# Pairing scores of one head with maxima of the other on the two row tiles, with a rearranged unit change

## The chip, the cores and the metric

The kernel runs on 1 core of one Trainium2 chip. The metric is the device time of one execution in microseconds; the time of a kernel is the median of its runs. Engines are called by the profile's names: PE (TensorE matmul), PEld (TensorE weight load), DVE (VectorE), ACT (ScalarE), POOL (GpSimd), SP (SyncE).

## The reference

A cross attention layer and a mixture of experts, both with residuals, on x of 1024 x 128 and a context of 6404 x 128 (float32):

```python
Q = (query @ w_q.T).reshape(b, sq, 16, 8).transpose(0, 2, 1, 3)      # query = layernorm(x)
K = (key @ w_k.T).reshape(b, sk, 16, 8).transpose(0, 2, 1, 3)        # key = value = ctx_1024
V = (value @ w_v.T).reshape(b, sk, 16, 8).transpose(0, 2, 1, 3)
scores = jnp.einsum('bhqd,bhkd->bhqk', Q, K) / math.sqrt(8) + alibi_bias
attn = jax.nn.softmax(scores, axis=-1)
x = x + jnp.einsum('bhqk,bhkd->bqhd', attn, V).reshape(b, sq, 128) @ w_o.T + b_o
...
x = x + experts(layernorm(x))      # 64 experts, top 3, capacity 64, gelu
```

The bias is a slope of the head times (key position - query position), so a softmax over 6404 keys needs the true maximum of each row.

## The kernel before, in words

**Units.** The attention is cut into 16 units (`UNIT`, `NU`): two halves of 512 queries times eight pairs of heads. Each unit is worked through twice. Pass A finds the row maxima: 52 steps (13 chunks of 494 keys times 4 tiles of 128 queries, `a_step`, L794 to L818), each of two matmuls, one per head of the pair, into two neighbouring PSUM banks (0 and 1, or 2 and 3), and one DVE reduction over both (`step`, L670). Pass B computes the scores transposed, one tile `kt` of 128 keys times 512 queries at a time (51 tiles), again one matmul per head (`scores`, L828 to L843). ACT takes the exponential of each head's tile (`exps`, L603), and `pv` (L845 to L859) multiplies the probabilities with the values, with the sum of each row as a ninth column.

**Row tiles.** A head has at most 64 contraction rows: head 0 lies on partitions 0 to 63, head 1 on 64 to 127, in `keys` and in `queries`. So a matmul takes half of the array's rows (64*128 in the profile), and the two heads' matmuls stand on different row tiles. `pv` uses column tiles of 32 (128*32 in the profile), four of them.

**Slots.** PE runs pass B of unit u beside pass A of unit u + 1. An order written out in a loop (L896 on) gives each slot of PE: the four-tile group `pv` of scores some slots back (`b_slot`), the two score matmuls of tile j (`scores`), then the two maxima matmuls of step i (`a_step`). Slot 51 of a unit has no scores. In the text, slot j means scores of tile j; pass A is four slots ahead (`SHIFT`), so its step 0 of the next unit falls in slot 48.

**What sets the order around the change.** Pass A's banks come free by `s_a_free` (DVE has reduced the step two before). Scores go round a ring of three banks, 4 to 6 (`ring_bank`, L780): a score matmul waits until ACT has taken the exponential of the entry three places earlier. So head 1 of tile j waits for the exponential of head 0 of tile j - 1. Two more things per unit take a place in the ring: the transposed maxima and the summed result. At the **unit change**, in this order:

- After step 51, DVE reduces the chunk maxima and splits them into two parts (`max_columns`, L675 to L683). PE transposes them with four transposes in slot 50 (`max_transpose`, L826), and ACT copies the two rows per head into `queries` (`max_rows`, L615), after all exponentials of the old unit and before those of the new one. The first scores of the new unit wait for it (`s_mrow`).
- The last `pv` of the old unit is in slot 5 of the new one. ACT copies bank 7 out (`copy_sums`, L609, after the exponentials of tile 4), and the first `pv` of the new unit, in slot 6, waits for that copy (`s_acc`), since it writes bank 7.
- In slot 8, between scores and maxima, four matmuls with a constant `fold` as moving operand (`fold_sums`, L874) transpose the copied sums to queries on partitions and add the two key parities in one go, 128 x 64 each. DVE then takes the reciprocal of the row sums and multiplies (`normalise`, L691 and L696), which frees the ring's bank (`s_acc_free`).

The last unit (`LAST`) has its pass B alone, with two tiles' scores at a time and exponentials over two banks (L598).

Of the kernel before, what the change touches and what calls it, by code (L numbers as in the profile page):

```python
# [15 lines left out]
P = 128  # L16
# [4 lines left out]
KT = 51  # L21
# [59 lines left out]

LAST = NU - 1
# [33 lines left out]
def constants():  # L116
# [30 lines left out]
    for h in range(2):  # L147
# [13 lines left out]
    fold = np.zeros((P, HALF), np.float32)  # L161
    fold[np.arange(P), np.arange(P) % HALF] = 1.0
# [7 lines left out]
        "c_fold": fold,  # L170
# [30 lines left out]
def build(nc, a, out):  # L201
    with ExitStack() as ctx:
# [28 lines left out]
        fold = sb("fold", [P, HALF])  # L231
# [27 lines left out]
        s_fold_c = sem("s_fold_c")  # L259
# [71 lines left out]
        with kctx:  # L331
# [128 lines left out]
            def _(pool):  # L460
# [11 lines left out]
                pool.dma_start(fold[:], a["c_fold"]).then_inc(s_fold_c, 16)  # L472
# [55 lines left out]
            def _(act):  # L528
# [100 lines left out]
            def _(dve):  # L629
# [56 lines left out]
                def normalise(u):  # L686
                    s, pair = UNIT[u]
                    ps = bank(sums_bank(u), QT * HALF).rearrange("q (t h v) -> q t h v", t=QT, h=2)
                    dve.wait_ge(s_folded, u + 1)
                    r = recip[:].rearrange("q (t h) -> q t h", t=QT)  # L690
                    dve.reciprocal(r, ps[:, :, :, DK]).then_inc(s_recip, 1)  # L691
                    dve.wait_ge(s_recip, u + 1)
# [3 lines left out]
                    dve.tensor_tensor(dst[:, pair, s], ps[:, :, :, 0:DK],  # L696
                                      recip[:].rearrange("q (t h o) -> q t h o", t=QT, o=1)
                                      .broadcast_to([P, QT, 2, DK]), ALU.mult).then_inc(s_acc_free, 1)
# [15 lines left out]
            def _(pe):  # L714
# [77 lines left out]
                def a_step(u, i):  # L792
# [16 lines left out]
                    b = (n % 2) * 2  # L809
# [4 lines left out]
                    for h in range(2):  # L814
                        r = slice(h * HALF, (h + 1) * HALF)
                        m = pe.matmul(bank(b + h, AW), queries[qb][r, t * P:(t + 1) * P], keys[kb][r, k0:k0 + AW],  # L816
                                      start=True, stop=True)
                    m.then_inc(s_a, 1)  # L818
# [10 lines left out]
                def scores(u, kt):  # L829
# [9 lines left out]
                    for h in range(2):  # L839
                        r = slice(h * HALF, (h + 1) * HALF)  # L840
# [20 lines left out]
                def fold_sums(u):  # L861
                    if u == 0:
                        pe.wait_ge(s_fold_c, 16)
# [505 lines left out]
```

## Time and profile before

| What | Value |
|---|---|
| Median of 3 runs | 1314.04 us (1311.91 to 1317.1) |
| Profiled execution: own time | 1319.42 us |
| Its span | 1317.4 us |
| PE busy | 1227.4 us, 93% |
| DVE busy | 1078.0 us, 82% (832 reductions of L670: 979.0 us) |
| ACT busy | 988.8 us, 75% (1530 exponentials of L603: 830.6 us) |
| Mean granted TensorE clock | 0.964 |

The attention fills the span from about 20 us to 1144 us; the experts and the result take the rest. A matmul's end in the profile is modelled, so a busy PE doesn't say that it streams at its peak: the time of a slot is read from the starts of the weight loads, which are recorded. A row of the timeline can merge several instructions of a kind (x2, x8), and then its start is that of the first and its length reaches to the end of the last.

### The profile page before, as it was taken

What the parts mean: (1) busy time and instruction counts of PE and PEld (TensorE: products, weight loads), DVE (VectorE), ACT (ScalarE), POOL (GpSimd) and SP (SyncE); (2) the same over time, 40 slices, a digit from 0 to 9 for tenths busy, and PEclk for the clock granted to TensorE, in tenths of its full rate; (3) what the DMA queues carried; (4) which work ended last, traced back from release to release, by engine and by line L of the source; (5) the groups of instructions that cost most, each with busy time, mean ns of one, the idle gap of its engine ahead of it and who ended that gap; (6) DMA issues with size and microseconds to landing.
All of it is one profiled execution on the core that took longest, in us unless ns stands there. A gap on an engine that the chain in (4) does not pass through costs nothing. (4 is left out here: it accounts for less than half of the span.)

```text
span 1317.4 us, 26569 instructions
## 1 busy us (share of the span) xinstructions
PE 1227.4 (93%) x11076; PEld 517.0 (39%) x11077; DVE 1078.0 (82%) x1161; ACT 988.8 (75%) x1770; POOL 121.3 (9%) x121
## 2 busy tenths in 40 slices
PE   7999999999999999999999999999999999742994
PEld 2444333333333333333333333333333334330663
DVE  5998999999999999999999999999999990150444
ACT  3448888888888888888888888888888889720442
POOL 8322000000000000000000000000000000015232
PEclk9998999999999999999999999999999999955997
DMA  4444160000000000000000000000000000241793
GB/s 154 168 152 102 69 184 33 35 24 34 24 34 24 34 25 34 25 33 26 32 26 32 26 32 27 31 27 31 28 30 28 16 1 1 73 161 51 264 379 121
DMA packets 41543, 86.60 MB, mean 66 GB/s; under 512 B 3996, under 2 KB 14307, under 8 KB 40164
## 3 DMA queue, kind: packets, MB, share of 16 engines
q1 hardware_dynamic: 38112, 78.22, 16.7%
q0 software_dynamic: 3312, 6.69, 2.1%
q8 instruction: 87, 1.43, 0.4%
q14 instruction: 32, 0.26, 0.1%
HBM read 70.09 MB, written 17.03 MB: 66 GB/s over the span
## 5 line engine op out<-in xcount | busy, mean ns | idle before, releaser
L670 DVE TENSOR_REDUCE chunk_max<-psum 128x2 f32<-128x988 f32 x832 | 979.0, 1185 | 66.8 <-PE psum L816 39.8
L603 ACT ACTIVATE probs<-psum 128x512 f32<-128x512 f32 x1530 | 830.6, 595 | 137.2 <-PE psum L842 112.1
L857 PE MATMUL psum<-probs,vstage 128*32 128x256 f32 x6528 | 525.6, 391 | 6.4 <-POOL vstage L464 4.9
L842 PE MATMUL psum<-queries,keys 64*128 64x512 f32 x1632 | 414.6, 497 | 2.4 <-ACT queries L615 1.3
L816 PE MATMUL psum<-keys,queries 64*128 64x494 f32 x1664 | 341.4, 396 | 2.6 <-DVE chunk_max L670 2.6
L842 PEld LDWEIGHTS psum<-queries,keys 64*128 64x128 f32 x1632 | 161.1, 184 | 333.0 <-ACT probs L603 290.0
L857 PEld LDWEIGHTS psum<-probs,vstage 128*32 128x32 f32 x6528 | 134.1, 108 | 287.9 <-ACT probs L603 257.7
L816 PEld LDWEIGHTS psum<-keys,queries 64*128 64x128 f32 x1664 | 166.4, 188 | 29.6 <-issue 17.9
L464 POOL COPY vstage<-values 128x816 f32<-128x816 f32 x16 | 13.8, 867 | 903.3 <-PE psum L857 896.2
L1101 ACT ACTIVATE vstage<-psum 128x512 f32<-128x512 f32 x32 | 17.5, 595 | 83.5 <-PE psum L1295 50.1
L1202 DVE COPY vstage<-psum 128x128 f32<-128x128 f32 x32 | 9.2, 291 | 53.7 <-PE psum L1295 28.3
L691 DVE RECIPROCAL recip<-psum 128x8 f32<-128x8 f32 x16 | 3.2, 198 | 56.4 <-PE psum L874 56.4
L598 ACT ACTIVATE probs<-psum 128x1024 f32<-128x1024 f32 x51 | 47.4, 1211 | 2.4 <-PE psum L842 2.1
L1065 POOL DMA_INDIRECT x_slots_d<-probs x24 | 23.8, 991 | 153.4 <-DVE probs L1179 146.4
L1071 POOL DMA_INDIRECT y_tokens_d<-vstage,values x32 | 31.3, 980 | 63.3 <-DVE vstage L1218 58.4
L1286 PE MATMUL psum<-ident,values 128*128 128x128 f32 x32 | 7.9, 326 | 26.0 <-DMA values<-x_slots_d 25.6
L1107 ACT ACTIVATE vstage<-vstage 128x512 f32<-128x512 f32 x32 | 20.1, 630 | 11.2 <-PE psum L1316 11.2
L1208 DVE TENSOR_TENSOR vstage<-psum,b_t 128x512 f32<-128x512 f32 x32 | 20.6, 686 | 6.8 <-PE psum L1305 6.8
L541 ACT ACTIVATE heads_out<-psum,blend 128x512 fp32r<-128x512 f32 (+1 forms) x13 | 10.0, 770 | 20.5 <-PE psum L730 20.5
L729 PE MATMUL psum<-w_pre,acc_copy 128*128 128x512 f32 (+1 forms) x26 | 17.2, 750 | 6.8 <-ACT queries L533 6.8
L1305 PEld LDWEIGHTS psum<-ident,vstage 128*128 128x128 f32 x128 | 16.7, 210 | 12.3 <-issue 12.3
L615 ACT ACTIVATE queries<-psum 2x512 fp32r<-2x512 f32 x32 | 18.9, 589 | 2.7 <-PE psum L826 2.0
(140 smaller groups left out, 458.8 us busy)
## 6 DMA issues: line engine op xcount, KB each, us to landing
w_late<-in_w SPq DMA_DIRECT2D x34, 512.0 KB, 10.5
w_pre<-in_w SPq DMA_DIRECT2D x30, 512.0 KB, 10.8
keys<-k_d SPq DMA_DIRECT2D x60, 128.0 KB
keys<-k_d SPq DMA_DIRECT2D x60, 120.0 KB
keys<-k_d SPq DMA_DIRECT2D x60, 96.0 KB
keys<-k_d SPq DMA_DIRECT2D x60, 64.0 KB
k_d<-probs SPq DMA_DIRECT2D x4, 768.0 KB, 4.6
x_slots_d<-heads_out POOLq DMA_DIRECT2D x1, 2064.0 KB, 15.2
```

Of the source, the lines that this page charges most:

```text
L598: act.activation(probs[:, o:o + 2 * QH], bank(WIDE_BANKS[kt % 3], 2 * QH), ACT.Exp).then_inc(s_exp, 1)
L603: act.activation(p_slot(u, kt, h), bank(4 + ring_score(u, kt, h) % SBANKS), ACT.Exp).then_inc(s_exp, 1)
L615: act.activation(queries[u % 3][r, :], bank(4 + ring_maxima(u) % SBANKS)[r, :], ACT.Copy).then_inc(s_mrow, 1)
L670: dve.tensor_reduce(chunk_max[:, o:o + 2], src[:, :, 0:AW], AX.X, ALU.max).then_inc(s_a_free, 1)
L816: m = pe.matmul(bank(b + h, AW), queries[qb][r, t * P:(t + 1) * P], keys[kb][r, k0:k0 + AW], start=True, stop=True)
L842: pe.matmul(bank(b), keys[u % 2][r, kt * P:(kt + 1) * P], queries[u % 3][r, :], start=True, stop=True).then_inc(s_s, 1)
L857: m = pe.matmul(bank(7)[g * 32:(g + 1) * 32, q], staged[:, u % 2, kt, h, :], p_slot(u, kt, h)[:, q], start=(n == 0), stop=(half == 1 and k ...
L1065: pool.indirect_dma_start(out=x_slots_d, out_offset=bass.IndirectOffsetOnAxis(ap=to_slot[:, c:c + 1], axis=0), in_=xk[k][:, t * (D + 1):(t ...
L1071: pool.indirect_dma_start(out=y_tokens_d, out_offset=bass.IndirectOffsetOnAxis(ap=x_in[p % (2 * XRING)][:, D:D + 1].bitcast(U32), axis=0), ...
L1101: act.activation(h_rows[p % 2], bank(2 + p % 2), ACT.Copy).then_inc(s_h, 1)
L1107: act.activation(h_gelu[p % 2], h_cols[p % 2], ACT.Gelu).then_inc(s_gelu, 1)
L1208: dve.tensor_tensor(h_cols[p % 2].rearrange("h (c e s) -> h c e s", c=HC, e=2), bank(4 + p % 2).rearrange("h (c e s) -> h c e s", c=HC, e= ...
```

## The change

Four edits, all in the attention.

1. **Pairing.** Where a slot has scores and a maxima step (slots 0 to 50 of units 0 to 14, but for the last three slots of unit 14), PE now issues scores of head 0, maxima of head 1, maxima of head 0, scores of head 1 (`scores_and_step`). Before it was scores of both heads, then maxima of both.
2. **Maxima at the unit change.** PE's transposes come one slot earlier, in slot 49, and ACT copies their rows before the exponentials of tile 50. The ring gives the maxima the place ahead of tile 50's scores.
3. **First `pv` of a unit.** In slot 6, `pv(u, 0)` comes behind the slot's scores and maxima.
4. **Summed result.** The four matmuls with `fold` become four transposes with `ident`, 128 x 128 each, behind the maxima of slot 8 (`turn_sums`); DVE adds the two parities with one more reduction, from PSUM into `sums`, and takes reciprocal and product from there. The reduction frees the bank. The constant `fold` and its load are gone.

```diff
 def ring_score(u, kt, h):
-    return ring_base(u) + 2 * kt + h + (1 if u and kt > FOLD_AT else 0)
+    return ring_base(u) + 2 * kt + h + (1 if u and kt > FOLD_AT else 0) + (1 if kt == KT - 1 else 0)
 def ring_maxima(u):
-    return ring_base(u) - 1
+    return ring_score(u - 1, KT - 1, 0) - 1 if u else 0
...
+                max_rows(0)
+                copy_values(NCHUNK - 1)
                 for u in range(NU):
-                    max_rows(u)
-                    if u == 0:
-                        copy_values(NCHUNK - 1)
                     for kt in range(KT):
+                        if kt == KT - 1 and u < LAST:
+                            max_rows(u + 1)
                         exps(u, kt)
...
-                    ps = bank(sums_bank(u), QT * HALF).rearrange("q (t h v) -> q t h v", t=QT, h=2)
+                    ps = bank(sums_bank(u)).rearrange("q (t b h v) -> q t h v b", t=QT, b=2, h=2)
+                    both = sums[:].rearrange("q (t h v) -> q t h v", t=QT, h=2)
                     dve.wait_ge(s_folded, u + 1)
+                    if u:
+                        dve.wait_ge(s_recip, 2 * u)
+                    dve.tensor_reduce(both, ps[:, :, :, 0:DK + 1, :], AX.X, ALU.add).then_inc(s_acc_free, 1)
...
+                def scores_and_step(u, kt, ua, i):
+
+                    if kt == 0:
+                        pe.wait_ge(s_mrow, 2 * (u + 1))
+                    score_head(u, kt, 0)
+                    a_waits(ua, i)
+                    a_head(ua, i, 1)
+                    a_head(ua, i, 0).then_inc(s_a, 1)
+                    score_head(u, kt, 1)
...
-                        m = pe.matmul(bank(b, HALF, t * HALF), acc_copy[:, t * P:(t + 1) * P], fold[:],
-                                      start=True, stop=True)
+                        m = pe.transpose(bank(b, P, t * P), acc_copy[:, t * P:(t + 1) * P], ident[:])
...
                 def b_slot(u, j):
                     if u and j < 6:
                         pv(u - 1, HALVES - 6 + j)
-                    elif u < NU and j >= 6:
+                    elif j > 6:
                         pv(u, j - 6)
-                    if u < NU and j < KT:
-                        scores(u, j)
+                def b_rest(u, j):
+                    if j == 6:
+                        pv(u, 0)
                     if u and j == FOLD_AT:
-                        fold_sums(u - 1)
+                        turn_sums(u - 1)
...
-                    if u and i == 2 and u <= NU:
+                    if 1 <= u <= NU and i == 1:
                         max_transpose(u - 1)
```

**The order on PE, a plain slot.** First before, then changed. In each row stand the line, what is written and read with buffer numbers, and what is waited for; psum<-queries,keys is a score matmul, psum<-keys,queries a maxima matmul, psum<-probs,vstage is `pv`.

```order
L842 MATMUL psum<-queries2,keys0 128x512 [waits s_exp] x2
L816 MATMUL psum<-keys1,queries0 128x494 [waits s_a_free]
L816 MATMUL psum<-keys1,queries0 128x494
L857 MATMUL psum<-probs,vstage 32x256 [waits s_exp]
L857 MATMUL psum<-probs,vstage 32x256 x3
```

```order
L852 MATMUL psum<-queries2,keys0 128x512 [waits s_exp]
L819 MATMUL psum<-keys1,queries0 128x494 [waits s_a_free]
L819 MATMUL psum<-keys1,queries0 128x494
L852 MATMUL psum<-queries2,keys0 128x512 [waits s_exp]
L877 MATMUL psum<-probs,vstage 32x256 [waits s_exp]
L877 MATMUL psum<-probs,vstage 32x256 x3
```

The second score matmul has moved behind both maxima matmuls; the wait for the maxima's banks now stands on the second matmul of the slot.

**The order on PE at the unit change, slots 50 to 0 before, slots 49 to 0 changed.** psum<-ident,max_cols are the transposes of the maxima.

```order
L842 MATMUL psum<-queries1,keys1 128x512 [waits s_exp] x2
L816 MATMUL psum<-keys1,queries0 128x494 [waits s_a_free]
L816 MATMUL psum<-keys1,queries0 128x494
L826 MATMUL psum<-ident,max_cols 128x128 [waits s_mx,s_exp]
L826 MATMUL psum<-ident,max_cols 128x128 x3
L857 MATMUL psum<-probs,vstage 32x256 [waits s_exp]
L857 MATMUL psum<-probs,vstage 32x256 x3
L816 MATMUL psum<-keys1,queries0 128x494 [waits s_a_free]
L816 MATMUL psum<-keys1,queries0 128x494
L857 MATMUL psum<-probs,vstage 32x256 [waits s_exp]
L857 MATMUL psum<-probs,vstage 32x256 x3
L842 MATMUL psum<-queries2,keys0 128x512 [waits s_exp,s_mrow]
```

```order
L833 MATMUL psum<-ident,max_cols 128x128 [waits s_mx,s_exp]
L833 MATMUL psum<-ident,max_cols 128x128 x3
L877 MATMUL psum<-probs,vstage 32x256 [waits s_exp]
L877 MATMUL psum<-probs,vstage 32x256 x3
L852 MATMUL psum<-queries1,keys1 128x512 [waits s_exp]
L819 MATMUL psum<-keys1,queries0 128x494 [waits s_a_free]
L819 MATMUL psum<-keys1,queries0 128x494
L852 MATMUL psum<-queries1,keys1 128x512 [waits s_exp]
...
L852 MATMUL psum<-queries2,keys0 128x512 [waits s_mrow]
```

The transposes now stand ahead of a whole slot with scores; the first scores of the new unit still wait for the copied rows.

**The order on PE in slots 6 to 8, before and changed.** psum<-fold,acc_copy and psum<-ident,acc_copy treat the copied sums.

```order
L857 MATMUL psum<-probs,vstage 32x256 [waits s_acc,s_vst,s_exp]
L857 MATMUL psum<-probs,vstage 32x256 x3
L842 MATMUL psum<-queries2,keys0 128x512 [waits s_exp] x2
L816 MATMUL psum<-keys1,queries0 128x494 [waits s_a_free]
...
L842 MATMUL psum<-queries2,keys0 128x512 [waits s_exp] x2
L874 MATMUL psum<-fold,acc_copy 128x64 [waits s_acc,s_exp]
L874 MATMUL psum<-fold,acc_copy 128x64 x3
L816 MATMUL psum<-keys1,queries0 128x494 [waits s_a_free]
```

```order
L852 MATMUL psum<-queries2,keys0 128x512 [waits s_exp] x2
L819 MATMUL psum<-keys1,queries0 128x494 [waits s_a_free]
L819 MATMUL psum<-keys1,queries0 128x494
L852 MATMUL psum<-queries2,keys0 128x512 [waits s_exp]
L877 MATMUL psum<-probs,vstage 32x256 [waits s_acc,s_vst,s_exp]
L877 MATMUL psum<-probs,vstage 32x256 x3
L877 MATMUL psum<-probs,vstage 32x256 [waits s_exp]
L877 MATMUL psum<-probs,vstage 32x256 x3
L852 MATMUL psum<-queries2,keys0 128x512 [waits s_exp]
...
L892 MATMUL psum<-ident,acc_copy 128x128 [waits s_acc,s_exp]
L892 MATMUL psum<-ident,acc_copy 128x128 x3
```

In the changed order the first row joins the second score of slot 5 with the first of slot 6; two `pv` groups stand together, and the transposes of the sums lie behind a whole slot's scores and maxima.

## Rows read from the trace of the kernel before

**Rows 1.** Timeline (start, length in us, idle before, releaser), plain slots of unit 6.

```profile
529.09 0.19 PEld L842 LDWEIGHTS psum<-queries,keys 64*128 64x128 f32 x2 [0.41 <-ACT probs L603]
529.20 0.19 PEld L816 LDWEIGHTS psum<-keys,queries 64*128 64x128 f32 x2
529.69 0.60 ACT L603 ACTIVATE probs<-psum 128x512 f32<-128x512 f32 x1 [0.20 <-PE psum L842]
529.74 0.16 PEld L857 LDWEIGHTS psum<-probs,vstage 128*32 128x32 f32 x8 [0.35 <-ACT probs L603]
529.86 1.19 DVE L670 TENSOR_REDUCE chunk_max<-psum 128x2 f32<-128x988 f32 x1
530.31 0.21 PEld L842 LDWEIGHTS psum<-queries,keys 64*128 64x128 f32 x2 [0.41 <-ACT probs L603]
530.98 0.16 PEld L857 LDWEIGHTS psum<-probs,vstage 128*32 128x32 f32 x8 [0.35 <-ACT probs L603]
531.55 0.18 PEld L842 LDWEIGHTS psum<-queries,keys 64*128 64x128 f32 x2 [0.41 <-ACT probs L603]
```

**Rows 2.** The same view, a slot in which the second score matmul came late.

```profile
545.10 0.50 PEld L842 LDWEIGHTS psum<-queries,keys 64*128 64x128 f32 x2 [0.41 <-issue]
545.42 0.29 PEld L816 LDWEIGHTS psum<-keys,queries 64*128 64x128 f32 x2
```

**Rows 3.** The same view, slot 8 of unit 6 with the fold, and DVE behind it.

```profile
505.76 0.19 PEld L842 LDWEIGHTS psum<-queries,keys 64*128 64x128 f32 x2 [0.41 <-ACT probs L603]
507.77 1.19 DVE L670 TENSOR_REDUCE chunk_max<-psum 128x2 f32<-128x988 f32 x1 [1.28 <-PE psum L816]
508.23 0.19 PEld L842 LDWEIGHTS psum<-queries,keys 64*128 64x128 f32 x2 [0.41 <-issue]
508.87 0.20 DVE L691 RECIPROCAL recip<-psum 128x8 f32<-128x8 f32 x1
509.25 1.18 DVE L670 TENSOR_REDUCE chunk_max<-psum 128x2 f32<-128x988 f32 x1
```

**Rows 4.** The same view, the unit change into unit 6 (slots 49 to 0).

```profile
491.31 0.20 PEld L842 LDWEIGHTS psum<-queries,keys 64*128 64x128 f32 x2 [0.41 <-ACT probs L603]
492.76 0.19 PEld L816 LDWEIGHTS psum<-keys,queries 64*128 64x128 f32 x2
493.79 0.16 PEld L857 LDWEIGHTS psum<-probs,vstage 128*32 128x32 f32 x8 [0.17 <-ACT probs L603]
494.25 1.20 ACT L615 ACTIVATE queries<-psum 2x512 fp32r<-2x512 f32 x2
494.36 0.19 PEld L816 LDWEIGHTS psum<-keys,queries 64*128 64x128 f32 x2 [0.41 <-issue]
494.79 0.16 PEld L857 LDWEIGHTS psum<-probs,vstage 128*32 128x32 f32 x8 [0.24 <-issue]
495.51 0.18 PEld L842 LDWEIGHTS psum<-queries,keys 64*128 64x128 f32 x2 [0.56 <-ACT queries L615]
```

**Rows 5.** The same view, slots 5 to 7 of unit 6 with the copy of the sums.

```profile
501.62 0.23 PEld L842 LDWEIGHTS psum<-queries,keys 64*128 64x128 f32 x2 [0.41 <-ACT probs L603]
502.46 1.11 ACT L603 ACTIVATE probs<-psum 128x512 f32<-128x512 f32 x2
503.30 0.19 PEld L842 LDWEIGHTS psum<-queries,keys 64*128 64x128 f32 x2 [0.41 <-ACT probs L603]
504.53 0.20 PEld L842 LDWEIGHTS psum<-queries,keys 64*128 64x128 f32 x2 [0.41 <-ACT probs L603]
```

**Rows 6.** The same view, the last unit's pass B, alone on PE.

```profile
1090.46 0.30 PEld L842 LDWEIGHTS psum<-queries,keys 64*128 64x128 f32 x4 [1.75 <-ACT queries L615]
1091.12 1.02 PEld L857 LDWEIGHTS psum<-probs,vstage 128*32 128x32 f32 x24 [0.37 <-issue]
1092.56 0.30 PEld L842 LDWEIGHTS psum<-queries,keys 64*128 64x128 f32 x4 [0.41 <-ACT probs L598]
1093.22 0.79 PEld L857 LDWEIGHTS psum<-probs,vstage 128*32 128x32 f32 x14 [0.36 <-ACT probs L598]
```

More of the change, by code:

```diff
@@ L230, in build @@
         ident = sb("ident", [P, P])
-        fold = sb("fold", [P, HALF])
+        sums = sb("sums", [P, QT * 2 * (DK + 1)])
         stats = sb("stats", [P, 9 * TILES])
@@ L695, in normalise @@
                     dst = heads_out[:].rearrange("q (s t g h d) -> q g s t h d", s=SQ // QH, t=QT, g=PAIRS_H, d=DK)
-                    dve.tensor_tensor(dst[:, pair, s], ps[:, :, :, 0:DK],
+                    dve.tensor_tensor(dst[:, pair, s], both[:, :, :, 0:DK],
                                       recip[:].rearrange("q (t h o) -> q t h o", t=QT, o=1)
-                                      .broadcast_to([P, QT, 2, DK]), ALU.mult).then_inc(s_acc_free, 1)
+                                      .broadcast_to([P, QT, 2, DK]), ALU.mult).then_inc(s_recip, 1)
                 for u in range(NU):
@@ L813, in a_step, with a_head @@
                         pe.wait_ge(s_a_free, n - 1)
-                    for h in range(2):
-                        r = slice(h * HALF, (h + 1) * HALF)
-                        m = pe.matmul(bank(b + h, AW), queries[qb][r, t * P:(t + 1) * P], keys[kb][r, k0:k0 + AW],
-                                      start=True, stop=True)
-                    m.then_inc(s_a, 1)
+                def a_head(u, i, h):
+                    c, t = divmod(i, QT)
+                    r, k0 = slice(h * HALF, (h + 1) * HALF), chunk_at(c)
+                    return pe.matmul(bank((u * STEPS + i) % 2 * 2 + h, AW), queries[u % 3][r, t * P:(t + 1) * P],
+                                     keys[u % 2][r, k0:k0 + AW], start=True, stop=True)
+                def a_step(u, i):
+                    a_waits(u, i)
+                    a_head(u, i, 0)
+                    a_head(u, i, 1).then_inc(s_a, 1)
                 def max_transpose(u):
@@ L839, in scores, with score_head @@
                     for h in range(2):
-                        r = slice(h * HALF, (h + 1) * HALF)
-                        b = WIDE_BANKS[kt % 3] + h if u == LAST else ring_bank(ring_score(u, kt, h))
-                        pe.matmul(bank(b), keys[u % 2][r, kt * P:(kt + 1) * P],
-                                  queries[u % 3][r, :], start=True, stop=True).then_inc(s_s, 1)
+                        score_head(u, kt, h)
+                def score_head(u, kt, h):
+                    r = slice(h * HALF, (h + 1) * HALF)
+                    b = WIDE_BANKS[kt % 3] + h if u == LAST else ring_bank(ring_score(u, kt, h))
+                    pe.matmul(bank(b), keys[u % 2][r, kt * P:(kt + 1) * P],
+                              queries[u % 3][r, :], start=True, stop=True).then_inc(s_s, 1)
+                def scores_and_step(u, kt, ua, i):
[6 more added lines that the diff above has]
+                    score_head(u, kt, 1)
                 def pv(u, n):
@@ L919, in _ @@
                     if b == FOLD_AT // 2:
-                        fold_sums(LAST - 1)
-                fold_sums(LAST)
+                        turn_sums(LAST - 1)
+                turn_sums(LAST)
         w_late = sb("w_late", [P, WLATE * WC])
```

32 lines of the change are left out of this document (16 added, 16 removed).

## The prediction

> **What bounds the kernel now.** I read the table of busy shares first: PE 93%, DVE 82%, ACT 75%. Then I read the timeline of plain slots by the starts of PE's weight loads. From slot 9 to slot 39 of unit 6, 30 slots take 545.10 - 508.23 = 36.87 us, 1.229 us each [rows 2, 3]. A slot is a chain on PE alone: from the scores' load to that of `pv` 0.65 us (529.09 to 529.74), from there to the next scores 0.57 us (529.74 to 530.31) [rows 1]. DVE needs 1.19 us per slot here, but where it is late it starts the next operation after 1.10 us (507.77 to 508.87) [rows 3], so it follows PE. In some slots ACT holds PE a little: the exponential of head 0 starts at 529.69, lasts 0.60 us and ends at 530.29; the next scores load at 530.31, the pair's two loads stand further apart (0.21 us in all against 0.19), and that slot takes 0.67 us to its `pv` instead of 0.65 [rows 1]. This is the ring: head 1 waits for head 0 of the tile before.
>
> Then I read the unit change, where slots are longer than 1.23 us: slot 8 takes 508.23 - 505.76 = 2.47 us [rows 3], slots 49 to 0 take 495.51 - 491.31 = 4.20 us [rows 4], and slot 5 takes 503.30 - 501.62 = 1.68 us [rows 5].
>
> **The change part by part.** The numbers are for one unit; units 1 to 14 have them all, so times 14.
>
> *Summed result.* In slot 8 the fold costs 2.47 - 1.23 = 1.24 us [rows 3]. Four transposes of the same shape are priced by those of the maxima: from the maxima's load to `pv` 493.79 - 492.76 = 1.03 us [rows 4], in a plain slot 529.74 - 529.20 = 0.54 us [rows 1], so they add 0.49 us. The gain is 1.24 - 0.49 = 0.75 us, 14 x 0.75 = **10.5 us**. DVE gets one more reduction: 144 elements per partition, between the 0.20 us of a reciprocal of 8 [rows 3] and the 1.19 us of 988 elements; a straight line between them gives 0.34 us. `normalise` then takes 0.38 (508.87 to 509.25) + 0.34 = 0.72 us [rows 3]. Its cover: slot 9 comes 1.23 + 0.49 us after slot 8, so its maxima are ready 0.49 us later than in a plain row of slots, and after a reduction DVE is free after 1.10 us: 1.10 + 0.72 against 1.72, 0.1 us late, which it makes up in one slot (1.10 against 1.23). Without that cover the 0.34 us would count, 4.8 us in 14 units. The ring's bank is freed by the reduction, ahead of reciprocal and product, so tile 10 waits no longer for it. The `fold` constant's load at the start costs and gains nothing: nothing waits for it until the first fold.
>
> *Maxima at the unit change.* Now slots 49 to 0 take 4.20 us [rows 4]. After the change: slot 49 with transposes 1.23 + 0.49, slot 50 1.23, slot 51 without scores 494.79 - 493.79 = 1.00 us [rows 4], in all 3.95, a gain of 0.25 us: 0.15 us is the first scores' wait for ACT's copy (494.79 + 0.57 = 495.36 against 495.51), the rest a wait of slot 50's maxima for DVE, which was behind after the unit's maxima; the earlier transposes cover it. 14 x 0.25 = **3.5 us**. What is queued behind: ACT's two copies, 1.20 us [rows 4], now delay the exponentials of tile 50. ACT begins slot 49's exponentials 0.60 us after its scores (529.09 to 529.69) [rows 1], so both and the copies end near 0.6 + 1.1 + 1.2 = 2.9 us; slot 50's are ready at 1.72 + 0.6 = 2.3 us, so they come 0.6 us late and end near 4.0 us. Slot 51 has none, and the new unit's first ones are due at 3.95 + 0.6 us: covered.
>
> *The last change, into unit 15.* No maxima are left on PE, and scores of the last unit start at 1090.46 [rows 6]. The copy of the rows now runs ahead of tile 50's exponentials, but the second burst needs these. The gain lies between the 0.25 us of the other changes and the 1.20 us of the copies; I take **1.0 us**. The fold there and the one at the end lose four of eight weight loads, the added reduction gives 0.34 us back at the very end: 0.5 us gain at most, 0.3 loss at least, taken as 0.
>
> *The first `pv` of a unit.* ACT's copy of the sums delays it, and slots 5 and 6 take 504.53 - 501.62 = 2.91 us for two slots' 2.46 [rows 5]. Now the scores of slot 6 go first, but head 1 of tile 6 needs the exponential of head 0 of tile 5, which is queued behind the copy: it starts at 502.46 and lasts 0.60, so that score loads near 503.1. From a pair's load to `pv` takes 494.79 - 494.36 = 0.43 us [rows 4], so `pv` comes at 503.53; three groups and the change to scores take 1092.56 - 1091.12 = 1.44 us [rows 6], one 0.57, so two take 1.01 and slot 7 starts at 504.54. It was 504.53: **0**. The wait moves from the `pv` to the second score.
>
> *Pairing.* Each slot has the same four matmuls, two on each row tile. (a) The second score now comes a pair later, 0.3 us, so ACT's hold in plain slots goes: the 0.02 us of held slots, and the one of 0.3 us in rows 2, of which units 1, 6 and 11 have one each: **0.9 us**. (b) Maxima of head 1 need their bank 0.34 us earlier: DVE's reduction starts at 529.86 and ends at 531.05, while the slot after next starts at 531.55 [rows 1]: 0.5 us to spare. (c) The first pair now holds 512 and 494 columns, the second 494 and 512. In rows 2 the maxima's first load stands behind the late second score (545.42 after 545.10), though its own row tile was free: PE issues in order. So the second pair starts when the longer one is through, and the slot ends like four score matmuls of 512 columns: 1093.22 - 1092.56 = 0.66 us to `pv` [rows 6], against 0.65 without a hold and 0.67 with one [rows 1]. With 0.66 in all 762 mixed slots the mean stays as it is: **0**; with 0.65 it would be 762 x 0.01 = 7 us less. I take 0, since rows 2 show order.
>
> The Trainium skill, TensorE: Matmul & The Clock Gate, Part 3 "The mechanism", says that matmuls keep program order in start and in end. That speaks against pairing unlike lengths; by it the term is 0, and if tiles ran freely the sum would be 7 us lower. Rows 2 agree as to starts; no row here shows ends of unlike neighbours.
>
> Sum: 10.5 + 3.5 + 1.0 + 0.9 = 15.9 us. The profiled execution, 1319.42 us, would take 1303.5; the median of the runs shown lies 5.4 us lower, at 1314.04, so I forecast **1298 us**.
>
> **The rivals.** *The waits go too, lower.* If tile 5's exponentials come early enough, the 0.45 us of slots 5 and 6 goes as well (14 x 0.45 = 6.3 us), and with free row tiles another 7: 1298 - 6 to 13 = 1285 to 1292. For it: two scores' groups and two `pv` groups now stand together; a lone `pv` group takes 0.57, one among three 0.48 [rows 1, 6]. Against it: the copy on ACT stays where it was. The Trainium skill, TensorEngine Tiling (Array Packing), "Key Properties", says that a change of tiling mode drains the engine; the new order has two such changes fewer per unit, which counts only if ACT isn't waited for.
>
> *Mixed pairs overlap less, slower.* Place: between the scores' load and `pv`, in 762 slots. Nothing in the trace shows a score and a maxima matmul side by side from the start. A second pair of matmuls costs 0.66 - 0.43 = 0.23 us [rows 4, 6], so with no overlap a slot gains two such pieces, 0.46 us, and the time is 1298 + 350 = 1648 us. It decides from 15.9 / 762 = 0.021 us a slot, a tenth of one pair; at a fifth, 0.046 us, the time is 1333 us. Against it: heads already run side by side from different tiles, loads and banks, and the hardware sees the same two row tiles.
>
> *Given back at the unit change, no change.* If the copies on ACT (1.20 us) aren't covered and PE waits 0.6 us for tile 50, and DVE's 0.34 us are felt, 0.94 x 14 = 13 us return: 1311 us.
>
> **How the numbers follow.** A measurement of this kernel can tell about 0.5% from no change, 6.6 us. Forecast case, 1292 to 1306 (the upper end keeps the fold's 10.5 us alone, 1303.5, and 2.6 us for the spread of runs): 0.66. Lower rival: 0.16. Given back: 0.08. Slower: 0.10. The range from 1286 to 1306 holds the first and most of the second. Faster 0.82, same 0.08, slower 0.10.
>
> **What would show it.** The transposes of the sums stand in slot 8, and slot 8 to 9 falls from 2.47 to about 1.72 us; slots 49 to 0 fall from 4.20 to 3.95; slots 5 and 6 stay near 2.9, with the wait now on a score; plain slots stay at 1.23 with 0.66 to `pv` and no late loads. The forecast is wrong if plain slots move by more than 0.01 us, or if a new wait for ACT or DVE stands at the change.

## The result, and the profile after

| Kernel | Median | Runs | Ratio to before, 95% interval |
|---|---|---|---|
| before | 1315.63 us | 6, 1311.91 to 1320.01 | |
| changed | 1295.01 us | 6, 1294.41 to 1305.44 | 0.9861, 0.9820 to 0.9902 |

The change makes the kernel faster by 20.6 us, 1.4%, and the interval of the ratio lies below 1; the forecast was 1298 us, the range 1286 to 1306. The profiled execution of the changed kernel took 1294.41 us, its span is 1292.4 us (before: 1319.42 and 1317.4).

From the page of the changed kernel: the busy shares, the costliest group of DVE, and the new reduction (group | busy us, mean ns of one | idle us before it).

```profile
PE 1206.1 (93%) x11012; PEld 501.6 (39%) x11013; DVE 1082.9 (84%) x1177; ACT 987.0 (76%) x1770; POOL 121.0 (9%) x120
...
L667 DVE TENSOR_REDUCE chunk_max<-psum 128x2 f32<-128x988 f32 x832 | 979.0, 1186 | 39.5 <-PE psum L819 14.7
L690 DVE TENSOR_REDUCE sums<-psum 128x72 f32<-128x144 f32 x16 | 4.8, 299 | 53.9 <-PE psum L892 53.9
```

The picture is the old one: PE is busy for 93% of the span, and DVE (979.0 us of maxima, as before) follows it. The 16 new reductions take 0.30 us each (L690).

The timeline of the changed kernel (start, length in us, idle before, releaser): slots 5 to 7 and slot 8 of unit 6, plain slots, the change into unit 7, the last change. L852 is the scores' line (before L842), L819 that of the maxima (L816), L877 `pv` (L857), L892 the transposes of the sums, L833 those of the maxima.

```profile
488.44 0.18 PEld L852 LDWEIGHTS psum<-queries,keys 64*128 64x128 f32 x1 [0.41 <-ACT probs L599]
488.80 0.60 ACT L605 ACTIVATE acc_copy<-psum 128x512 f32<-128x512 f32 x1
489.23 0.19 PEld L819 LDWEIGHTS psum<-keys,queries 64*128 64x128 f32 x2
489.28 2.08 ACT L599 ACTIVATE probs<-psum 128x512 f32<-128x512 f32 x4
489.94 0.18 PEld L852 LDWEIGHTS psum<-queries,keys 64*128 64x128 f32 x1 [0.53 <-ACT probs L599]
491.37 0.18 PEld L852 LDWEIGHTS psum<-queries,keys 64*128 64x128 f32 x1 [0.41 <-ACT probs L599]
...
492.60 0.18 PEld L852 LDWEIGHTS psum<-queries,keys 64*128 64x128 f32 x1 [0.41 <-ACT probs L599]
493.25 0.42 PEld L892 LDWEIGHTS psum<-ident,acc_copy 128*128 128x128 f32 x4 [0.35 <-ACT probs L599]
493.84 0.16 PEld L877 LDWEIGHTS psum<-probs,vstage 128*32 128x32 f32 x8 [0.17 <-ACT probs L599]
494.41 0.18 PEld L852 LDWEIGHTS psum<-queries,keys 64*128 64x128 f32 x1 [0.41 <-ACT probs L599]
494.46 0.30 DVE L690 TENSOR_REDUCE sums<-psum 128x72 f32<-128x144 f32 x1
...
515.19 0.18 PEld L852 LDWEIGHTS psum<-queries,keys 64*128 64x128 f32 x1 [0.41 <-ACT probs L599]
515.19 0.29 PEld L819 LDWEIGHTS psum<-keys,queries 64*128 64x128 f32 x2
515.30 0.19 PEld L852 LDWEIGHTS psum<-queries,keys 64*128 64x128 f32 x1
515.84 0.16 PEld L877 LDWEIGHTS psum<-probs,vstage 128*32 128x32 f32 x8 [0.35 <-ACT probs L599]
516.41 0.18 PEld L852 LDWEIGHTS psum<-queries,keys 64*128 64x128 f32 x1 [0.41 <-ACT probs L599]
...
543.45 0.18 PEld L852 LDWEIGHTS psum<-queries,keys 64*128 64x128 f32 x1 [0.41 <-ACT probs L599]
544.11 0.42 PEld L833 LDWEIGHTS psum<-ident,max_cols 128*128 128x128 f32 x4 [0.36 <-ACT probs L599]
545.09 1.20 ACT L611 ACTIVATE queries<-psum 2x512 fp32r<-2x512 f32 x2
...
547.47 0.18 PEld L852 LDWEIGHTS psum<-queries,keys 64*128 64x128 f32 x1 [0.41 <-issue]
...
1063.24 0.42 PEld L852 LDWEIGHTS psum<-queries,keys 64*128 64x128 f32 x2 [0.41 <-issue]
1064.93 1.20 ACT L611 ACTIVATE queries<-psum 2x512 fp32r<-2x512 f32 x2
1065.56 0.16 PEld L877 LDWEIGHTS psum<-probs,vstage 128*32 128x32 f32 x8 [0.24 <-issue]
1066.18 0.30 PEld L852 LDWEIGHTS psum<-queries,keys 64*128 64x128 f32 x4 [0.47 <-ACT queries L611]
```

- **Plain slot** [rows 1]: a score and a maxima load start together (515.19), the other two by 515.30; `pv` stands 0.65 us after the scores, the next slot at 1.22 us. ACT's hold is gone, which in rows 1 stood in one slot in two. Of the three long holds, the one of rows 2 among them, about 0.08 us each is left: these slots took 0.95 to 0.96 us to `pv` before and take 0.73 to 0.74.
- **Slot 8** [rows 3]: 494.41 - 492.60 = 1.81 us for 2.47. The transposes stand where the next `pv` would, and push it by 493.84 - 493.25 = 0.59 us.
- **Unit change** [rows 4]: 547.47 - 543.45 = 4.02 us for 4.20. ACT's copies (545.09, 1.20 us) end 1.2 us ahead of the new unit's first scores, which wait for nothing ("issue").
- **Slots 5 to 7** [rows 5]: 491.37 - 488.44 = 2.93 us for 2.91. The wait has moved: the load at 489.94 is slot 6's second score, which waits for the exponential that ACT begins after the copy (488.80 + 0.60). Slot 6's maxima (489.23) stand ahead of it.
- **Last change** [rows 6]: 1066.18 - 1063.24 = 2.94 us, where 4.20 us stood before.

The next table has the same for the kernels that follow: differences of weight loads' starts, in us, as means over units 2 to 13. A plain slot is a fortieth of the way from slot 9 to slot 49; "units 2 to 13" is the time from unit 2's first scores to unit 14's; the last column is slot 49 of unit 14 to unit 15.

| Kernel | plain slot | scores to `pv` | slots 5 to 7 | slot 8 to 9 | 49 to 50 | 50 to 0 | units 2 to 13 | last change |
|---|---|---|---|---|---|---|---|---|
| before | 1.230 | 0.662 | 2.897 | 2.462 | 1.240 | 2.960 | 793.38 | 4.20 |
| changed | 1.224 | 0.654 | 2.929 | 1.808 | 1.806 | 2.211 | 780.11 | 2.94 |
| e1, old pairs | 1.230 | 0.662 | 3.152 | 1.808 | 1.814 | 2.215 | 786.37 | 2.94 |
| e2, new pairs alone | 1.224 | 0.655 | 2.893 | 2.259 | 1.220 | 3.017 | 787.77 | 4.20 |
| e3, last two exchanged | 1.224 | 0.655 | 2.930 | 1.808 | 1.806 | 2.211 | 780.09 | 2.94 |
| e4, same tile next | 1.226 | 0.657 | 2.926 | 1.813 | 1.812 | 2.208 | 781.65 | 2.94 |
| e5, first `pv` in front | 1.224 | 0.654 | 2.899 | 1.808 | 1.806 | 2.211 | 779.70 | 2.94 |
| e7, sums copied by DVE | 1.223 | 0.654 | 2.612 | 1.807 | 1.806 | 2.212 | 775.98 | 2.94 |
| e8, copy between | 1.224 | 0.654 | 2.764 | 1.808 | 1.806 | 2.212 | 778.03 | 2.94 |

**Where the 25.0 us between the two profiled executions went.** From the start of unit 1's scores to unit 15's it is 925.59 us before and 908.87 after: 16.7 us. Term by term, per unit: slot 8 -0.654, slots 5 to 7 +0.03, all other slots but the unit change -0.30 (slots 9 to 49 from 49.213 to 48.945 = -0.268, slots 0 to 5 from 6.112 to 6.081 = -0.031). That is -0.92 x 14 = -12.9. Slots 49 to 0 went from 4.200 to 4.017 = -0.183, and 13 of the 14 such changes lie in this stretch (the one into unit 1 lies in unit 0): -2.4. The last change gives -1.26, in all -16.6.

The rest lies elsewhere: unit 0's scores start at 93.40 for 98.48 (-5.1), unit 0 itself takes 2.5 us less, and from unit 15 to the end it is 0.7 us less. Of the 2.5 us, the edits made 0.43, from slot 9 of unit 0 on (53.39 to 52.96, with pairs and one unit change). The 5.1 us, the other 2.0 and the 0.7 are of the size by which executions of one kernel differ, as the last pair of experiments shows, and no edit is needed to explain them.

### The profile page after: what moved, and what is told of

Its sections match the earlier page's. It is cut to its first block and busy times, and to the rows that moved or that the text cites. A ratio compares the mean times of both kernels' runs of the same rounds, so it can differ in the third digit from the quotient of the medians.

```text
span 1292.4 us, 26471 instructions
## 1 busy us (share of the span) xinstructions
PE 1206.1 (93%) x11012; PEld 501.6 (39%) x11013; DVE 1082.9 (84%) x1177; ACT 987.0 (76%) x1770; POOL 121.0 (9%) x120
## 3 DMA queue, kind: packets, MB, share of 16 engines
q1 hardware_dynamic: 38112, 78.22, 17.1%
## 5 line engine op out<-in xcount | busy, mean ns | idle before, releaser
L667 DVE TENSOR_REDUCE chunk_max<-psum 128x2 f32<-128x988 f32 x832 | 979.0, 1186 | 39.5 <-PE psum L819 14.7
L852 PE MATMUL psum<-queries,keys 64*128 64x512 f32 x1632 | 577.3, 448 | 3.2 <-ACT probs L599 3.2
L819 PE MATMUL psum<-keys,queries 64*128 64x494 f32 x1664 | 576.3, 441 | 1.6 <-DVE chunk_max L667 1.5
L877 PE MATMUL psum<-probs,vstage 128*32 128x256 f32 x6528 | 521.6, 390 | 1.5 <-ACT acc_copy L605 1.5
L852 PEld LDWEIGHTS psum<-queries,keys 64*128 64x128 f32 x1632 | 239.1, 185 | 333.0 <-ACT probs L599 305.2
L819 PEld LDWEIGHTS psum<-keys,queries 64*128 64x128 f32 x1664 | 233.7, 185 | 27.2 <-issue 15.8
L877 PEld LDWEIGHTS psum<-probs,vstage 128*32 128x32 f32 x6528 | 135.1, 108 | 278.2 <-ACT probs L599 234.1
L1127 ACT ACTIVATE vstage<-psum 128x512 f32<-128x512 f32 x32 | 17.5, 595 | 83.3 <-PE psum L1321 50.1
L1228 DVE COPY vstage<-psum 128x128 f32<-128x128 f32 x32 | 9.3, 292 | 53.5 <-PE psum L1321 28.1
L690 DVE TENSOR_REDUCE sums<-psum 128x72 f32<-128x144 f32 x16 | 4.8, 299 | 53.9 <-PE psum L892 53.9
L1234 DVE TENSOR_TENSOR vstage<-psum,b_t 128x512 f32<-128x512 f32 x32 | 20.6, 686 | 6.8 <-PE psum L1331 6.8
L1331 PEld LDWEIGHTS psum<-ident,vstage 128*128 128x128 f32 x128 | 16.7, 210 | 12.3 <-issue 12.3
L1244 DVE COPY vstage<-psum 128x128 f32<-128x128 f32 x32 | 9.3, 292 | 13.5 <-PE psum L1342 13.5
```

Of the source, the lines that this page charges most:

```text
L667: dve.tensor_reduce(chunk_max[:, o:o + 2], src[:, :, 0:AW], AX.X, ALU.max).then_inc(s_a_free, 1)
L819: return pe.matmul(bank((u * STEPS + i) % 2 * 2 + h, AW), queries[u % 3][r, t * P:(t + 1) * P], keys[u % 2][r, k0:k0 + AW], start=True, st ...
L852: pe.matmul(bank(b), keys[u % 2][r, kt * P:(kt + 1) * P], queries[u % 3][r, :], start=True, stop=True).then_inc(s_s, 1)
L877: m = pe.matmul(bank(7)[g * 32:(g + 1) * 32, q], staged[:, u % 2, kt, h, :], p_slot(u, kt, h)[:, q], start=(n == 0), stop=(half == 1 and k ...
L1234: dve.tensor_tensor(h_cols[p % 2].rearrange("h (c e s) -> h c e s", c=HC, e=2), bank(4 + p % 2).rearrange("h (c e s) -> h c e s", c=HC, e= ...
L1331: m = pe.transpose(bank(4 + p % 2, P, c * P), rows[:, c, :], ident[:])
```

## The experiments

**e1_unit_only: the changed unit change with the old pairs.** Against the changed kernel:

```diff
                     score_head(u, kt, 0)
-                    a_waits(ua, i)
-                    a_head(ua, i, 1)
-                    a_head(ua, i, 0).then_inc(s_a, 1)
                     score_head(u, kt, 1)
+                    a_waits(ua, i)
+                    a_head(ua, i, 0)
+                    a_head(ua, i, 1).then_inc(s_a, 1)
```

> The changed kernel with its pairing undone: scores of both heads, then maxima of both, all else as changed. Theory A (the unit change brings most, the pairing takes ACT's hold out of the plain slots): plain slots go back from 1.223 to 1.230 us, slots 5 and 6 grow from 2.93 to about 3.16 us, since the maxima now also stand behind the second score that waits for ACT; from the first scores of unit 2 to those of unit 14 it takes 780.1 + 12 x (0.3 + 0.23) = 786.5 us (before 793.4), and the time is near 1302 us. Rival B (the pairing matters nowhere, the shorter plain slots come from the unit change): 780 us and 1295 us. Rival C (the pairing brings most): 790 us or more, 1310 us.

Measured: 1303.09 us median of 4 runs, ratio 0.9910 (0.9886 to 0.9933). In twelve units it is 6.26 us slower than the changed kernel (786.37 for 780.11), 0.52 us a unit. Its plain slots are those of before (1.230). Timeline of e1, slots 5 to 7 of unit 6:

```profile
491.49 0.21 PEld L852 LDWEIGHTS psum<-queries,keys 64*128 64x128 f32 x2 [0.41 <-ACT probs L599]
...
492.99 0.18 PEld L852 LDWEIGHTS psum<-queries,keys 64*128 64x128 f32 x1 [0.80 <-ACT probs L599]
493.00 0.29 PEld L819 LDWEIGHTS psum<-keys,queries 64*128 64x128 f32 x2
...
494.65 0.18 PEld L852 LDWEIGHTS psum<-queries,keys 64*128 64x128 f32 x2 [0.41 <-ACT probs L599]
```

Slot 6's second score waits for ACT until 492.99, and here the maxima stand behind it (493.00): 3.16 us to slot 7. In the changed order they stand ahead of it (489.23 before 489.94) and run during the wait: 2.93 us. So the pairing is worth two things: 0.0062 us in each of some 45 plain slots, 0.28 us a unit, and 0.22 us in slots 5 to 7, which the moved `pv` would have lost without it.

**e2_pair_only: the new pairs in the kernel before.** The fold is called behind the slot's scores and maxima, since the pairs have no place between them.

```diff
-                    if u < NU and j < KT:
-                        scores(u, j)
-                    if u and j == FOLD_AT:
-                        fold_sums(u - 1)
...
+                    if attending and j < KT and u < NU:
+                        scores_and_step(ub, j, u, i)
...
+                    if attending and ub and j == FOLD_AT:
+                        fold_sums(ub - 1)
```

> The kernel before with the pairing alone; the fold of slot 8 keeps its four matmuls but has to stand behind the slot's paired matmuls. Theory A: plain slots 1.223 us instead of 1.230, slot 8 some 0.2 us shorter by the place of the fold, slots 49 to 0 and slot 5 as before or nearly; unit 2 to unit 14 takes 793.4 - 12 x 0.5 = 787 us, the time is near 1308 us. Rival B (pairing alone does nothing): 793 us, 1315 us. Rival C (pairing brings most): 783 us or less, 1302 us.

Measured: 1307.86 us median of 10 runs, ratio 0.9955 (0.9924 to 0.9985). In twelve units it gains 793.38 - 787.77 = 5.6 us, 0.47 a unit: plain slots at 1.224, and slot 8 at 2.26 for 2.46 with the old fold. Timeline of e2, slot 8 of unit 6 (L891 fold, L874 `pv`):

```profile
506.42 0.97 PEld L891 LDWEIGHTS psum<-fold,acc_copy 128*128 128x128 f32 x8 [0.36 <-ACT probs L603]
507.45 0.16 PEld L874 LDWEIGHTS psum<-probs,vstage 128*32 128x32 f32 x8
```

The fold has eight loads for its four matmuls, the transposes have four. Behind the maxima it pushes `pv` by 507.45 - 506.42 = 1.03 us, between scores and maxima it cost 2.462 - 1.230 = 1.23. So of the changed kernel's gain in slot 8, 0.20 us is the place, and 2.259 - 1.808 = 0.45 us the transposes instead of the fold. At the unit change the pairing alone gains nothing: slots 49 to 0 take 4.24 us for 4.20.

**e3_swap_last and e4_same_tile: does PE issue in order, so that a pair's longer matmul holds the next pair?** Scores have 512 columns, maxima 494. e3 exchanges the last two matmuls; e4 puts the two maxima in the other order, so that the second matmul of the slot is on the row tile of the first, and waits for it, while the third finds its own tile free.

```diff
# e3
                     a_head(ua, i, 1)
-                    a_head(ua, i, 0).then_inc(s_a, 1)
                     score_head(u, kt, 1)
+                    a_head(ua, i, 0).then_inc(s_a, 1)
# e4
                     a_waits(ua, i)
-                    a_head(ua, i, 1)
-                    a_head(ua, i, 0).then_inc(s_a, 1)
+                    a_head(ua, i, 0)
+                    a_head(ua, i, 1).then_inc(s_a, 1)
                     score_head(u, kt, 1)
```

> The changed kernel with the last two matmuls of a paired slot exchanged: scores of head 0, maxima of head 1, scores of head 1, maxima of head 0. If PE holds the second pair until the longer one of the first is through (the prediction's step c), row tile 1 now gets its second matmul after 494 columns and the slot ends 18 columns earlier: plain slots 1.216 instead of 1.223 us, unit 2 to unit 14 takes 775.5 instead of 780.1 us, 1290 us. If the tiles run free of each other, nothing changes: 1.223 us, 780.1 us, 1295 us.

> The changed kernel with scores of head 0, maxima of head 0, maxima of head 1, scores of head 1: neighbours in the program stand on the same row tile at both ends. If PE starts matmuls in program order, the middle two still overlap, but the slot is three pieces long instead of two: about 0.21 us more per slot, plain slots near 1.43 us, 762 x 0.21 = 160 us more, about 1455 us. If each row tile takes its own matmuls in its own order, nothing changes: 1.223 us, 1295 us. The run prices what a pair that doesn't overlap costs.

Measured: e3 1298.31 us median of 5 runs, ratio 0.9902 (0.9868 to 0.9936), and its twelve units take what the changed kernel's take (780.09 for 780.11). The median lies 3 us above the forecast; in the profiled execution 3.3 us more than in the changed kernel's lie in unit 0, ahead of the units compared here. e4 had one run, 1298.32 us; its plain slot is 1.226 us, 0.002 longer. Timeline of e4, one plain slot, loads and matmuls of PE:

```profile
601.25 0.18 PEld L852 LDWEIGHTS psum<-queries,keys 64*128 64x128 f32 x1 [0.41 <-ACT probs L599]
601.26 0.29 PEld L819 LDWEIGHTS psum<-keys,queries 64*128 64x128 f32 x2
...
601.25 0.49 PE L852 MATMUL psum<-queries,keys 64*128 64x512 f32 x1
601.26 0.48 PE L819 MATMUL psum<-keys,queries 64*128 64x494 f32 x1
601.59 0.39 PE L852 MATMUL psum<-queries,keys 64*128 64x512 f32 x1
601.59 0.38 PE L819 MATMUL psum<-keys,queries 64*128 64x494 f32 x1
```

If matmuls started in program order, score and first maxima would run one after the other, and the slot would grow by about one more pair's start. It doesn't: one maxima matmul starts beside the score (601.25 and 601.26), the other two at 601.59. The single records tell which: the maxima load that carries the wait for the banks, the second in the program, stands 0.108 us after the score's, the third in the program 0.007 us. So it is the third that started first, and the second came 0.338 us after the slot's start. A row tile takes its own next matmul, though one of the other tile that stands ahead has not begun.

The completion is another matter. In e4 the matmul that raises `s_a` started first, yet the increment is recorded 0.735 us after the slot's start, as in the changed kernel, and DVE's reduction starts at 0.76 us in both. By these times it is reported only when the matmul ahead of it in the program is through, which began at 0.338 us and lasts 0.376 us by the profile's model. The Trainium skill, TensorE: Matmul & The Clock Gate, Part 3 "The mechanism", says that matmuls keep program order in start and in end. The trace of e4 differs as to starts (0.007 us against 0.338 us) and agrees as to what is signalled.

Rows 2 had shown something narrower: a load whose semaphore is not there yet holds the loads behind it. That stays true, and e1 shows it again (493.00 behind 492.99).

**e5_pv0_front: the first `pv` of a unit ahead of slot 6's scores again.**

```diff
-                    elif j > 6:
+                    elif j >= 6:
                         pv(u, j - 6)
                 def b_rest(u, j):
-                    if j == 6:
-                        pv(u, 0)
```

> The changed kernel with the third edit undone: the first group of probabilities times values of a unit stands in front of slot 6's scores again. Theory (ACT's copy of the sums holds slots 5 and 6 either way, first by the group's own wait, else by the exponential queued behind the copy): slots 5 and 6 take 2.89 us, as in the run with the pairing alone, against 2.93; the rest as in the changed kernel, unit 2 to unit 14 near 779.6 us. Rival (the new place saves a wait): 3.2 us or more, unit 2 to unit 14 at 783 us or more.

Measured: one run, 1305.8 us. Its start was late (unit 0's scores at 102.45 us for 93.40), so its time can't be set beside the changed kernel's; its units can. Slots 5 to 7 take 2.899 us for 2.929, twelve units 779.70 for 780.11. The third edit alone is worth nothing, or costs 0.03 us a unit.

The trace of before shows something that the prediction left out: the first `pv` of a unit waits for two copies, ACT's of the sums and POOL's of the next values (`s_vst`). Timeline of before, the first `pv` of unit 6:

```profile
501.76 0.87 POOL L464 COPY vstage<-values 128x816 f32<-128x816 f32 x1 [65.18 <-PE psum L857]
502.73 0.64 PE L857 MATMUL psum<-probs,vstage 128*32 128x256 f32 x8 [0.35 <-POOL vstage L464]
```

POOL's copy ended last, at 502.63, 0.05 us behind ACT's (501.98 + 0.60 = 502.58, from the same timeline), and so it does in units 2 to 13 of before and of e5. With `pv` in front, taking ACT's copy away would therefore leave POOL's in its place. In the changed order the first `pv` comes at 490.37 and POOL's copy has ended at 489.46, so it counts no more. That the third edit is needed for what e7 gains is an inference from these rows; e7 with the old place was not run.

**e7_dve_copy and e8_copy_between: take ACT's copy away from slots 5 to 7.** In e7 DVE copies the sums, ahead of the maxima step of slot 5. In e8 ACT copies them between the two exponentials of tile 5.

```diff
# e7
-                    act.activation(acc_copy[:], bank(7), ACT.Copy).then_inc(s_acc, 1)
+                    dve.tensor_copy(acc_copy[:], bank(7)).then_inc(s_acc, 1)
...
+                        if u >= 2 and i == SHIFT + 5:
+                            copy_sums(u - 2)
                         step(u, i)
# e8
+                        if kt == 5 and h == 0 and u:
+                            copy_sums(u - 1)
...
-                        if kt == 4 and u:
+                        if kt == 4 and u == LAST:
                             copy_sums(u - 1)
```

> The changed kernel with the copy of the sums on DVE, ahead of the reduction of step 9 (slot 5), instead of on ACT. Theory (the wait in slots 5 and 6 is ACT's: the exponential behind the copy): it goes, slots 5 and 6 take about 2.63 us instead of 2.93, unit 2 to unit 14 takes 780.1 - 12 x 0.3 = 776.5 us, the time is 4 to 5 us lower, near 1290 us. DVE's copy of about 0.7 us makes the next reductions late by as much, and PE has 0.5 us to spare plus the two slots' own length. Rival (DVE's lateness takes the place of the wait): slots 5 to 9 stay as long in sum or grow, 780 us or more.

> The changed kernel with ACT's copy of the sums put between the exponentials of head 0 and head 1 of tile 5, instead of ahead of both (the last unit as it was). Theory (head 0's exponential behind the copy is what the second score of slot 6 waits for): slots 5 and 6 take about 2.70 us, the group behind now waits for the copy, unit 2 to unit 14 takes 780.1 - 12 x 0.23 = 777.4 us, 3 us lower in all. Rival (the copy costs ACT's time wherever it stands): 2.93 us, 780 us.

Measured: e7 1289.74 us median of 6 runs, ratio 0.9799 (0.9755 to 0.9843); e8 1293.86 us median of 5 runs, 0.9816 (0.9765 to 0.9866). Timelines of slots 5 to 7 in unit 6, first e7 (L853 scores, L697 the copy):

```profile
497.57 0.18 PEld L853 LDWEIGHTS psum<-queries,keys 64*128 64x128 f32 x1 [0.41 <-ACT probs L599]
498.22 0.68 DVE L697 COPY acc_copy<-psum 128x512 f32<-128x512 f32 x1
498.76 0.18 PEld L853 LDWEIGHTS psum<-queries,keys 64*128 64x128 f32 x1 [0.21 <-ACT probs L599]
...
500.19 0.18 PEld L853 LDWEIGHTS psum<-queries,keys 64*128 64x128 f32 x1 [0.41 <-ACT probs L599]
```

and e8 (L854 scores):

```profile
498.38 0.18 PEld L854 LDWEIGHTS psum<-queries,keys 64*128 64x128 f32 x1 [0.41 <-ACT probs L599]
499.40 0.59 ACT L607 ACTIVATE acc_copy<-psum 128x512 f32<-128x512 f32 x1
499.56 0.18 PEld L854 LDWEIGHTS psum<-queries,keys 64*128 64x128 f32 x1 [0.21 <-ACT probs L599]
500.11 0.62 PEld L879 LDWEIGHTS psum<-probs,vstage 128*32 128x32 f32 x16 [0.37 <-issue]
...
501.14 0.18 PEld L854 LDWEIGHTS psum<-queries,keys 64*128 64x128 f32 x1 [0.41 <-ACT probs L599]
```

In e7 slot 6's second score comes 1.19 us after slot 5's scores (498.76 - 497.57), in the changed kernel 1.50 (489.94 - 488.44): that is the whole difference, 2.61 us for 2.93. DVE's 0.68 us make no new wait in the slots around, which stay at 1.223. What is left over two plain slots (2.45 us) is 0.17 us; the second score still waits for ACT there (498.76). In e8 the second score comes as early (499.56 - 498.38 = 1.18 us), but `pv` now waits for the copy, which ends at 499.99 (500.11), so only half of it is won: 2.76 us, where 2.70 was expected. So the wait in slots 5 to 7 of the changed kernel is ACT's copy ahead of tile 5's exponential, as the prediction had it.

**e9_changed_beside and e10_dve_copy_beside: the changed kernel and e7's once more, side by side.** No edit.

> The changed kernel once more, beside the next one on the same chip. Theory: 1295 us, unit 2 to unit 14 takes 780.1 us whatever the time of the start, which moves with the moment at which the clock rises (15 to 38 us so far).

> The kernel with the copy of the sums on DVE, beside the changed one on the same chip. Theory: 14 x 0.3 = 4 us below the changed kernel and some 25 us below the kernel before, near 1290 us; unit 2 to unit 14 takes 776.0 us. Rival (its lower median was the start's clock): the same time as the changed kernel within 1 us.

Measured: changed 1294.89 us (median of 5 runs; ratio 0.9853, 0.9804 to 0.9902), DVE copy 1290.64 us (6 runs; 0.9818, 0.9777 to 0.9860). The intervals of the ratios overlap; the medians differ by 4.25 us. In the traces twelve units take 780.10 and 775.95 us, 0.35 us less a unit, which times 14 is 4.8 us. By the medians and in the traces this version beats both kernels.

The two runs of e7's kernel also tell about the start. Unit 0's scores began at 102.71 us in one, at 91.81 in the other. Timeline of PE in the first, e7 (L820 is the maxima's line):

```profile
30.29 0.78 PE L820 MATMUL psum<-keys,queries 64*128 64x494 f32 x2
31.00 2.07 PE L756 MATMUL psum<-w_pre,wk_t 128*128 128x512 f32 x2
...
38.52 0.49 PE L820 MATMUL psum<-keys,queries 64*128 64x494 f32 x2
38.94 1.13 PE L732 MATMUL psum<-w_pre,acc_copy 128*128 128x512 f32 x2
...
101.28 0.78 PE L820 MATMUL psum<-keys,queries 64*128 64x494 f32 x2
101.99 0.80 PE L772 MATMUL psum<-wv_t,w_pre 128*128 128x128 f32 x2
```

and in the second, e10:

```profile
14.16 1.23 PE L732 MATMUL psum<-w_pre,acc_copy 128*128 128x512 f32 x2
16.16 1.12 PE L732 MATMUL psum<-w_pre,acc_copy 128*128 128x512 f32 x2
```

The same instructions take 2.07 us up to 33 us in the one run; in the other they take 1.12 us from 16 us on. That moves the start by 10.9 us, and the span by 11.3 (1297.2 to 1285.9).

It is no property of an edit. In the eleven traces unit 0 begins late where PE becomes quick late, whatever the kernel. The first entry of the granted clock in the trace, at full speed, stands at 14.2 to 15.3 us where unit 0 begins at 91.5 to 93.5 us (changed, e1, e3, e4, e9, e10), at 38 us where it begins at 102.5 to 103.4 (e2, e5, e7, e8), and at 27.5 us in before, which begins at 98.48. Unit 0's first nine slots differ between executions too: the changed kernel took 10.96 us for them in its own trace and 12.97 in e9's, before 12.99. So does the stretch from unit 15 to the end: 226.18 us for the changed kernel and 227.41 in e9, before 226.91.

## Why the prediction was right, and where its steps were not

The forecast of 1298 us was 3 us above the median, and faster was given 0.82. The sum was 15.9 us; 16.7 us were gained from unit 1's scores to unit 15's and 0.4 in unit 0. That the sum came so near is in part luck: the price of the transposes was set too low, so the two terms with transposes gave 2.2 us less than forecast, and the pairing was set too low and gave 3.3 us more.

- **Summed result: 10.5 us forecast, 9.2 measured** (0.654 x 14). Slot 8 became 1.81 us, not 1.72. The mis-sized term is the price of four transposes: 0.49 us forecast, 1.808 - 1.223 = 0.585 us measured. It was taken as 1.03 us from the maxima's load to `pv` less 0.54 us of a plain slot. But in the trace that maxima load had come late, 0.21 us after its scores' load (492.55, below) where a plain slot has 0.11 (529.09 to 529.20 [rows 1]), while `pv` is counted from the scores: 493.79 - 492.55 = 1.24 us, less the 0.65 of a plain slot, is 0.59. That was there to be read. DVE's added reduction took 0.30 us for the 0.34 estimated, covered as said: slots 9 to 49 have a mean of 48.945 / 40 = 1.224 us. Timeline of before, the scores of slot 50 in the change into unit 6:

```profile
492.55 0.19 PEld L842 LDWEIGHTS psum<-queries,keys 64*128 64x128 f32 x2 [0.41 <-ACT probs L603]
```

- **Maxima at the unit change: 3.5 us forecast, 2.6 measured** (0.183 x 14). The same term: slot 49 took 1.806, not 1.72; slots 50 and 51 took 2.211 against the 2.23 predicted. The cover for ACT's copies held (545.09 + 1.20 against 547.47).
- **Last change: 1.0 us forecast, 1.26 measured.** The copy is hidden nearly whole: the first scores of unit 15 come 0.62 us after the last `pv` (1065.56 to 1066.18), 0.05 us later than the 0.57 us without a wait. The gain is a little above the 1.20 us that was named as the upper end.
- **First `pv`: 0 forecast, +0.4 us measured** (0.03 x 14). The step held in its mechanism after the change, a wait of the second score behind ACT's copy, which e7 and e8 show by moving the copy. For the kernel before it named ACT's copy alone, where POOL's ended last (e5).
- **Pairing: 0.9 us forecast, 4.2 measured.** Step (c), that "PE issues in order" so that a slot takes 0.66 us to its `pv`, failed: it takes 0.654, where slots without a hold took 0.651 before. e3 and e4 show that a row tile starts its own next matmul and does not wait for the longer one of the other tile. So the end of ACT's hold, (a), is not eaten up by the unlike lengths: the 0.02 us hold stood in about half of all slots (their mean to `pv` is 0.662 us, unheld ones take 0.651, held ones 0.667 to 0.673), and its end is worth 0.30 us a unit, 4.2 us in 14. e1 shows the same from the other side: with the old pairs the plain slots are back at 1.230 us. The prediction had named 7 us (0.01 us in 762 slots) as what free row tiles would give; slots 9 to 49 fell by 0.268 / 40 = 0.0067 us each.

The rivals: *mixed pairs overlap less* is disproved: with a score beside a maxima matmul from the start a slot takes 0.654 us to `pv`, 0.003 us more than with like pairs and no hold. *Given back at the unit change* did not come: the copies are covered. *Lower* had its free row tiles, not its end of the wait in slots 5 to 7; with both, e10 reached 1290.64 us, inside the 1285 to 1292 given for it, though by one more edit. What the two fewer changes between groups of unlike tiles are worth, which this rival named, no run separates.

The median fell by 20.6 us and not by 17.1, since runs differ in their start, by more than 10 us in e7's kernel. The quickest runs of both kernels, 1311.91 and 1294.41, differ by 17.5 us, and those beside e9 by as much (1311.58 and 1294.12). How much of the rest each kernel lost to the start in its other runs is not shown, since only one or two executions of each were traced.

## What to carry to other kernels

Price an inserted piece as the difference of two stretches that begin with the same event in the same state: here one load had come 0.1 us late and the other had not, and that 0.1 us, times 28, was a 2.7 us error in the price. When one matmul of a slot waits for another engine, put work without that wait ahead of it: in e1 the loads behind a waiting one stood still, though one of them went to the other tile, and slots 5 to 7 took 3.15 us for 2.93. A copy in the middle of an engine's stream costs what stands behind it, so give it to the engine with slack at that moment, here DVE for ACT. Compare kernels by the stretch that the edit touches: the start alone moved whole executions of one kernel by 11 us.

## What the runs showed of the hardware that was not expected

- Two row tiles take their matmuls independently as long as no wait is open: the third matmul of e4's slot started 0.007 us after the first, the second at 0.338 us. The signal of completion keeps program order (0.735 us in both orders), so one increment on the last of a pair stayed safe to wait on.
- Unlike lengths cost next to nothing: with 512 columns beside 494 a slot takes 0.654 us to `pv`, with two and two alike 0.651.
- The moment at which PE's matmuls become quick differs from run to run of one kernel, and with it the end. PE had begun at 7.20 us in e7 and at 6.94 us in e10 with the same instructions; in e10 they were quick from 14 to 16 us on, in e7 not yet at 33 us. It is the clock, by these rows: two maxima matmuls push the next one by 0.71 us at 30.29 in e7, as at 101.28, where the granted clock reads 0.50 (1.2 GHz; from 100 to 112 us), and by 0.42 us at 38.52, where it reads 1.00 (2.4 GHz). In the early stretch the view prints 1.00 as well, but the trace's first entry of the clock stands at 37.9 us in e7 and at 14.6 us in e10, so the 1.00 ahead of it is no reading. What decides the moment stays open.
